# Two convolution blocks on one core: VectorE's statistics of the next image placed ahead of the residual sum

## The diff under test

Inside one step of VectorE's phase, the statistics of the next image's chunk (`chunk_stats`) and the sum of the next chunk of the last part (`add`) change places. Nothing else differs.

```diff
                         if j == 4:
                             rest_edge(m, 0)
+                    if stats and j + ahead < CH:
+                        chunk_stats(m + 1, j + ahead)
                     if mix and j + 1 < CH:
                         add(j + 1)
-                    if stats and j + ahead < CH:
-                        chunk_stats(m + 1, j + ahead)
                     if stats:
                         at = {CH - 8: [0], CH - 7: [1], CH - 6: [2], CH - 4: [3, 4]}
```

## The program it belongs to

```python
# layer 0: dense 3x3 convolution with masked weights
x = x + conv3x3(gn(x), weight * masks) + bias          # 64 -> 64 channels
# layer 1: 31x1 and 1x31 depthwise filters on channels 0..15, then 1x1 and gelu
z = gn(x)
z1 = dw_31x1(dw_1x31(z[:, :16])); z2 = z[:, 16:]
x = x + gelu(conv1x1(concat(z1, z2)) + b1)

def gn(v, G=32):       # groups of 2 channels, mean and variance over (2, H, W)
    g = v.reshape(B, G, C // G, H, W)
    return ((g - mean(g)) / sqrt(var(g) + 1e-5)).reshape(v.shape)
```

## The kernel as it stood

| | before |
|---|---|
| time, median of 3 (lowest, highest) | 4853.3 us (4852.7, 4864.8) |
| profiled execution: its own time | 4856.0 us |
| profiled execution: span of the trace | 4854.2 us |
| granted TensorE clock, mean | 0.875 of full speed |
| TensorE matmul busy | 3650.7 us (75%) |
| VectorE busy | 3142.7 us (65%), 4937 instructions |
| ScalarE busy | 2184.3 us (45%) |
| DMA moved | 892.64 MB, mean 184 GB/s |

### Its profile

The page is one execution under the profiler, slowest core; times in us unless marked ns, Lnnn a source line. Parts: engine busy times, 40 slices in busy tenths (PEclk is TensorE's granted clock), DMA queues, the critical chain, the costliest instruction groups (busy, mean ns, idle before and its releaser), DMA issues.

```text
span 4854.2 us, 150897 instructions
## 1 busy us (share of the span) xinstructions
PE 3650.7 (75%) x60162; PEld 2654.7 (55%) x60162; DVE 3142.7 (65%) x4937; ACT 2184.3 (45%) x2845; POOL 17.7 (0%) x36
## 2 busy tenths in 40 slices
PE   2877868778687786877868678687686867868896
PEld 1664655546455564654646546455464554646662
DVE  6856757567575675756757567575575756758583
ACT  1334545445454454534545435454454543545555
POOL 0000000000000000000000000000000000000000
PEclk9988988889898898988989889898898988989896
DMA  9767777777777777777777777777777777777667
GB/s 212 188 162 171 185 191 180 192 172 183 186 181 191 172 186 190 182 185 170 192 187 183 192 167 194 181 183 195 167 199 172 187 195 168 206 170 184 171 175 206
DMA packets 414676, 892.64 MB, mean 184 GB/s; under 512 B 85316, under 2 KB 209348, under 8 KB 410308
## 3 DMA queue, kind: packets, MB, share of 16 engines
q1 hardware_dynamic: 234260, 522.44, 43.5%
q10 hardware_dynamic: 179632, 359.62, 29.2%
HBM read 569.77 MB, written 311.95 MB: 182 GB/s over the span
## 4 chain that ended last, share of the span: by engine, by line
issue 90%; DMA 3%; PE 3%; ACTq 1%; DVE 1%; SPq 1%; ACT 1%; POOL 0%; POOLq 0%; DVEq 0%
DMA x<-s_x_split 2%; PE ps L552 1%; DMA gt<-in_x 1%; ACTq L399 1%; PE ps L644 1%; PE ps L646 0%; PE ps L574 0%; DVE st L681 0%; SPq L238 0%; DMA s_dw_out<-dwt 0%; DMA x<-s_dw_out 0%; ACT gt L416 0%; POOL v L336 0%; ACTq L390 0%; DMA zt<-s_x_split 0%
## 5 line engine op out<-in xcount | busy, mean ns | idle before, releaser
L552 PE MATMUL ps<-zh,wt 64*64 64x448 f16 (+1 forms) x34560 | 1994.8, 360 | 84.8 <-issue 48.0
L552 PEld LDWEIGHTS ps<-zh,wt 64*64 64x64 f16 x34560 | 1337.0, 114 | 662.7 <-issue 371.8
L810 DVE SCALAR_TENSOR_TENSOR gt<-gt,v,x 128x896 f32<-128x896 f32 x434 | 498.6, 1149 | 1087.9 <-DMA x<-s_x_split 868.8
L574 PE MATMUL ps<-x,w1n 64*64 64x448 f32 x3584 | 560.5, 696 | 853.7 <-ACT gt L416 697.1
L552 PE MATMUL ps<-zl,wt 64*64 64x448 f16 (+1 forms) x17280 | 1122.1, 349 | 1.7 <-issue 1.7
L414 ACT ACTIVATE gt<-ps,v 128x448 f32<-128x448 f32 x434 | 274.9, 633 | 1531.5 <-issue 1285.6
L552 PEld LDWEIGHTS ps<-zl,wt 64*64 64x64 f16 x17280 | 680.4, 111 | 188.2 <-issue 27.5
L574 PEld LDWEIGHTS ps<-x,w1n 64*64 64x64 f32 x3584 | 136.4, 153 | 1023.8 <-issue 1006.6
L821 DVE SCALAR_TENSOR_TENSOR x<-ps,v,xt 64x448 f32<-64x448 f32 x896 | 611.7, 683 | 13.2
L357 ACT ACTIVATE zh<-xt,v 128x896 f16<-128x896 f32 x448 | 509.2, 1137 | 215.2 <-PE ps L552 80.0
L416 ACT ACTIVATE gt<-ps,v 64x448 f32<-64x448 f32 x868 | 545.7, 629 | 10.8
(11 more groups left out here) (95 smaller groups left out, 1401.4 us busy)
## 6 DMA issues: line engine op xcount, KB each, us to landing
out_y<-gt SPq DMA_DIRECT2D x868, 224.0 KB, 2.9
xs<-in_x SPq DMA_DIRECT2D x463, 224.0 KB, 5.5
xt<-in_x SPq DMA_DIRECT2D x454, 224.0 KB, 5.2
xt<-in_x ACTq DMA_DIRECT2D x442, 224.0 KB, 4.4
xs<-in_x ACTq DMA_DIRECT2D x229, 224.0 KB, 5.4
s_x_split<-x ACTq DMA_DIRECT2D x896, 56.0 KB, 4.1
zt<-s_x_split SPq DMA_DIRECT2D x256, 196.0 KB, 5.9
s_dw_out<-dwt ACTq DMA_DIRECT2D x256, 196.0 KB, 2.8
```

The lines of the kernel that those rows point to most:

```text
L552: ins = nc.tensor.matmul(ps[tile_of(h, g), conv_bank(c) + g, e * W:(e + nr) * W], wt[halves[h], hl, 3 * ky + kx, :], zz[halves[h], row:row ...
L574: ins = nc.tensor.matmul(ps[tile_of(h, g), mix_bank(n, j) + g, 0:N], w1n[halves[h], :], x1[halves[h], r:r + 2, :], start=True, stop=True)
L810: dve_.scalar_tensor_tensor(result(n, j), result(n, j), col(B0), x1[:, BL * j:BL * j + BL, :], ALU.add, ALU.add).then_inc(sum_done, 1)
```

## Timing with the edit

Faster: a run takes 11.7% less time than it did.

| | before | after |
|---|---|---|
| time, median (lowest to highest) | 4859.1 us (4852.7 to 4866.9) | 4288.0 us (4283.8 to 4296.5) |
| ratio to before, 95% interval | | 0.8826 (0.8805 to 0.8848) |
| profiled execution: its own time, span | 4856.0, 4854.2 us | 4283.8, 4281.9 us |
| mean granted TensorE clock | 0.875 | 0.916 |
| bytes moved by DMA | 892.64 MB | 892.64 MB |

The kernel became 571 us faster, 11.7%. VectorE has the same 4937 instructions and is busy for about as long (3142.7 us before, 3152.1 after); what went is idle time.

What follows compares the result with a forecast made beforehand. The prediction took a loop through three queues to bound the first sixteen steps of fourteen images. Cutting each step from 9.8 to 7.7 us saves 16 x 2.1 x 14 = 470 us, giving 4385 us, range 4290 to 4560.

Steps and rivals of the forecast that it cites:

- The loop binds, not an engine: First sixteen steps of fourteen images: a loop through three queues sets the step, 9.2 us a turn, not any engine's work.
- The restore would be issued about when the present sum starts: ScalarE's queue, no longer held by the statistics, issues the next row's x1 restore about when the present sum starts.
- The loop would then span two steps, 6.8 us each: 6.6 us of VectorE work, 0.8 us to the restore's issue, 6.2 us to landing: 13.6 us in two steps.
- The DMA would set a floor of 7.1 us per step: Sixteen steps: 27.3 MB at some 240 GB/s need 113 us, 7.1 per step, as the next floor.
- 7.7 us per step: Step time taken for the sixteen steps, with the larger load in every fourth, down from 9.8 us.
- The statistics might wait for their own loads: Strongest counter-case: statistics' loads land later under denser traffic, holding up sum and store 1 us a step; time near 5070 us.
- Steps without statistics would stay as they are: Steps that measure no next-image chunk do not change; the DMA already runs at 202 GB/s there.

## Afterwards

### Why the direction and the mechanism were right and the size too small

The main cause of the 571 us: before the change, a wait inside ScalarE's in-order DMA queue tied the restore of the x1 rows to the sum before it. The queue stood blocked until a chunk of the next image had been measured (it went on 0.16 us after the end of those statistics); VectorE measured that chunk only after the sum; the restore that the next sum needs stood behind the blocked entry. One turn was 9.2 us where VectorE has 6.4 us of work. With the statistics ahead of the sum, the queue is released before the sum starts, and the restore lands behind VectorE's other work. In one image the sixteen steps that measure a chunk of the next image went from 157.2 to 116.6 us; timed from sum to sum, such steps took 553 us less in the fourteen images together, of 571.

- *The loop binds, not an engine.* Right, and shown from both sides. With VectorE's order left as before and only the statistics loads of these phases moved from ScalarE's queue to SyncE's, the kernel took 4189.5 us, 0.8615 of the time before. With the new order, and ScalarE's queue made to wait for the sum ahead of that load, it took 4693.3 us, 0.9632. So filling idle time on VectorE is not what did it: the same order of VectorE's work, with the same loads on the same queues, gives 4288 us with the queue free and 4693 with it held. An estimate of the parts: allowing for the 71 us that the added wait cost in the first steps of the fourteen images, some 240 us of the gain come from the turn being shorter by the statistics (4859 to 4622), some 330 us from the queue no longer waiting for the sum (4622 to 4288).
- *The restore would be issued about when the present sum starts.* Right: 0.9 us after it (1992.18 and 1991.30 in the trace after).
- *The loop would then span two steps, 6.8 us each.* Too long. It took 6.2 us from issue to sum, as read in one step before; after the change a restore issued 5.5 us ahead of its sum no longer held it up (median landing of these loads 4.0 us in the stretch, 5.3 before). The loop is off the critical path in plain steps, which take 6.41 us of pure VectorE work.
- *The DMA would set a floor of 7.1 us per step.* This is the step that failed. It stretched the 174 GB/s of the sixteen steps, moved at a DMA busy share of 0.72, to some 240 GB/s at full share, and took that for the limit. In its place VectorE's own work set the plain steps: 6.41 us each, without a wait. And 240 GB/s was no limit: with the statistics loads on SyncE's queue the kernel moved the same bytes at 255 GB/s, 6.7 us per step. The rows before the change held a warning: the twelve steps without statistics moved 202 GB/s at a share of 0.75, which by the same division is 269 GB/s and a floor of 6.3 us, below VectorE's work. Where the limit of the DMA lies in these steps, no run shows.
- *7.7 us per step, with a larger load (filtered planes, two loads of 224 KB) ahead of the restore in every fourth.* Measured 7.3. The larger load does cost, as was said: the sums' waits for restores, up to 5.7 us, come to 12.5 us in the sixteen steps, 0.8 per step where 0.6 was allowed over the floor. The plain steps carried the error. The 0.41 us too much, times 16 times 14, is 92 us, nearly all of the 97 us between the forecast of 4385 us and the 4288 measured, and it put the lower end of the range, 4290, 2 us above the time.
- *The statistics might wait for their own loads.* It did not happen: 78.5 us of such waits after, 80.0 before, and none in the sixteen steps of one image.
- *Steps without statistics would stay as they are.* They did: 68.8 us at 203 GB/s after, 71.3 us at 202 before.

What remains in the fourth steps is open. With the restore issued ahead of the larger load the kernel took 4244.8 us, about 1% less than after the change, but the wait went over to the next restore. A plain step has about 0.1 us left too: with the old order of VectorE's work and the statistics loads on SyncE's queue it took 6.28 us and not 6.41, most of it because the evacuation did not stand right behind the sum that it waits for.

### What to carry to other kernels

When an engine waits for a DMA, look at when that DMA was issued and what its queue was waiting for just before; an unrelated load with a semaphore wait, ahead of it in an in-order queue, can close a loop through several engines that no busy share shows. Moving work ahead of a stalled instruction is worth more than the idle time it fills if something downstream waits for that work, and the same gain may be had by putting the blocked load on another queue. A rate divided by a busy share is not a limit of the DMA; look whether another stretch of the same trace gives the same figure. The Trainium skill (DMA: Bandwidth & Descriptors, "Issuing engines are not separate DMA queues") says that starting DMAs on several engines saves only the time it takes to start them, since all run on the same DMA engines. The measurement differs here: moving 15 loads per image, of 0.48 us of issue each, to another engine's queue (about 100 us of issue in fourteen images) took 676 us off (4865.5 to 4189.5 us), by taking a wait out of a queue in which something else stood behind it.

### What the hardware did that was not expected

- The bytes moved per unit of DMA busy share were not constant. In the sixteen steps they were 174 GB/s at 0.72 (242 at full share by division) before, 235 at 0.90 (261) after, and 255 at 0.98 (260) with the loads on SyncE's queue; in the twelve steps without statistics 202 at 0.75 (269) before; and around one wait of the kernel after 213 at a share of 1.00. So it is not a matter of the load alone. The 240 GB/s taken for the limit were passed by 6%.
- TensorE's granted clock in the sixteen steps, a mean over its two levels (1.2 and 2.4 GHz), rose from 0.84 to 0.95 of full speed while its busy share rose from 73% (114.78 of 157.20 us) to 84% (98.45 of 116.60 us). The rise went with the denser work, and no run here separates the two. VectorE's evacuations had hardly waited for TensorE before (0.1 us in the stretch), so the clock is hardly where the time came from.
